# Expert stage of a graph network: both up matrices as one, in three column groups of three-term split products

**Trace summary.** One profiled execution on the slowest core, in us unless ns is written; L12 is line 12 of the kernel. 1 busy time (PEld: TensorE's weight loads), 2 busy tenths in 40 slices (PEclk: granted clock), 3 DMA queues, 4 the chain that ended last, 5 costly groups with the idle time before them and its releaser, 6 DMA issues. The chain is left out here.

```text
span 4343.2 us, 62800 instructions
## 1 busy us (share of the span) xinstructions
PE 3816.4 (88%) x19319; PEld 3089.7 (71%) x19320; DVE 2419.7 (56%) x4813; ACT 1344.3 (31%) x3443; POOL 754.2 (17%) x611
## 2 busy tenths in 40 slices
PE   2888778999999999999995899688999997099995
PEld 1444437989989899898994788457888886066663
DVE  7766475565555655556554655546777764322223
ACT  0123221121121211212111544337888861011110
POOL 0000000000000000000000200007888850401110
PEclk9999999999999999999997999899999997599998
DMA  3123213322222222222220211013333324100102
GB/s 109 26 58 71 63 45 96 86 70 86 87 74 86 71 86 86 74 86 74 83 84 2 81 30 29 27 37 91 93 93 93 94 68 155 70 28 30 33 30 101
DMA packets 318712, 302.40 MB, mean 70 GB/s; under 512 B 108504, under 2 KB 294045, under 8 KB 317807
## 3 DMA queue, kind: packets, MB, share of 16 engines
q1 hardware_dynamic: 258437, 226.34, 18.1%
q0 software_dynamic: 56288, 65.77, 5.5%
q10 hardware_dynamic: 3722, 6.88, 0.5%
HBM read 244.73 MB, written 53.75 MB: 69 GB/s over the span
## 5 line engine op out<-in xcount | busy, mean ns | idle before, releaser
L950 PE MATMUL bank<-a_wide,parts 128*128 128x448 f32 x4200 | 872.3, 367 | 0.0
L950 PEld LDWEIGHTS bank<-a_wide,parts 128*128 128x128 f32 x4200 | 785.6, 188 | 77.9 <-issue 10.7
L2083 POOL DMA_INDIRECT rows<-h_dram,src_t x400 | 494.7, 1237 | 123.3 <-DVE prod L2272 84.0
L2199 ACT ACTIVATE hot<-eq,ea 125x80 f32<-125x80 f32 x1600 | 413.3, 351 | 0.0
L910 POOL TENSOR_TENSOR nf_g<-nf,nf_g 128x896 fp32r<-128x896 f32 x42 | 94.7, 2255 | 1624.2 <-ACT nf_g L1110 1624.2
L1018 DVE CAST a_wide<-a_cols 128x2240 fp32r<-128x2240 bf16 x210 | 274.3, 1323 | 141.4 <-PE bank L950 141.4
L959 PE MATMUL bank<-nf_g,whh 128*128 128x448 f32 x1512 | 338.8, 368 | 0.0
L959 PE MATMUL bank<-msg,wc 128*128 128x448 f32 x1512 | 338.0, 368 | 0.0
L2125 PEld LDWEIGHTS bank<-prod,hot 125*80 125x80 f32 x2400 | 295.0, 150 | 54.0 <-issue 0.7
L748 DVE TENSOR_SCALAR hot_at<-iota_at,edge_at,tile_at 125x1000 f16 x516 | 256.5, 545 | 130.8 <-PE bank L784 84.3
L2125 PE MATMUL bank<-prod,hot 125*80 125x128 f32 x2400 | 328.3, 273 | 0.0
(11 more groups left out here) (373 smaller groups left out, 5381.0 us busy)
## 6 DMA issues: line engine op xcount, KB each, us to landing
a_cols<-a_dram SPq DMA_DIRECT2D x210, 560.0 KB, 4.0
a_dram<-a_cols SPq DMA_DIRECT2D x16, 1250.0 KB, 8.0
w<-in_w SPq DMA_DIRECT2D x4, 2728.0 KB
deg_bc<-deg_dram SPq DMA_DIRECT2D x42, 224.0 KB, 3.1
gate_bc<-gate_dram SPq DMA_DIRECT2D x42, 224.0 KB, 3.2
x_b<-x_slots SPq DMA_DIRECT2D x56, 132.0 KB, 2.1
x_slots<-no_rows SPq DMA_DIRECT2D x1, 7168.0 KB
rows<-h_dram,src_t POOLq DMA_INDIRECT x400, 4.2
```

What stands on the lines that cost most here:

```text
L950: ins = nc.tensor.matmul(p_msg[f][:, 0:GW], parts[:, m, c * HB + k, f * 128:(f + 1) * 128], a_wide[u % 2][:, k, :], start=(c == 0 and k == ...
L2083: nc.gpsimd.indirect_dma_start(out=rows[n % ITC][:, :], out_offset=None, in_=h_dram, in_offset=bass.IndirectOffsetOnAxis(ap=src_t[:, n:n + ...
L2199: ins = nc.scalar.activation(hot[:, q % 2, j, m, :], eq[:, q % 2, j, :], ACT.Copy, scale=ea4[:, q * UC + j, m:m + 1])
```

**Old kernel.**

| | us |
|---|---|
| time, median of 3 runs (lowest, highest) | 4363.91 (4361.63, 4370.13) |
| profiled execution, its own time | 4344.95 |
| its span | 4343.2 |
| TensorE busy (share of the span) | 3816.4 (88%) |
| VectorE busy | 2419.7 (56%) |
| ScalarE busy | 1344.3 (31%) |
| first and last matmul of `up` begin, from the start of the span | 3793.4 and 4289.3 |

**Computes.**

```python
E, C, H = 8, 256, 682
xn = _layernorm(x)                           # 3125 x 256
probs = softmax(router(xn)); topk_probs, topk_idx = top_k(probs, 2)
h1 = einsum('nc,ehc->neh', flat, w1)
h3 = einsum('nc,ehc->neh', flat, w3)
h = silu(h1) * h3
y = einsum('neh,ech->nec', h, w2)
out = x + einsum('ne,nec->nc', gates, y)     # gates: the two probabilities, normalised
```

**Modification.** The up matrices `w1` and `w3` of an expert now lie side by side as one matrix of 1364 columns, which is worked on in three groups of 456, 456 and 452 columns. `up` computes each group as a three-term product of values in type F32R (fp32r in the profile): x and w are each split into a high part (the value converted to F32R) and a low part (the value less the high part), and the products high x high, high x low and low x high are summed. The low x low term is left out. For x the two parts are made from PSUM once per block. The parts of the weights are made anew for each block from the float32 weights in SBUF: ScalarE writes the high part, VectorE the low part, three times per block, into a single pair of buffers that `up` of the block before must have released. The register of the expert's number is now read by ScalarE and VectorE too, and TensorE needs it for `down` alone. The transposes of the rows of block n+1 stand ahead of `down` of block n-1 instead of behind it.

```diff
--- before.py
+++ after.py
@@ -184,7 +184,7 @@
             slot_i = sb(ctx, "slot_i", [RT, NT, TOP], I32)
             expert_i = sb(ctx, "expert_i", [1, NBLK], I32)
             with ExitStack() as ctx_w:
-                w13 = sb(ctx_w, "w13", [128, E1, 2, KD, HID1])
+                w13 = sb(ctx_w, "w13", [128, E1, KD, 2 * HID1])
                 w2 = sb(ctx_w, "w2", [128, E1, len(HCH), D])
                 w_in = nc.alloc_semaphore(name="e_w_in")
                 with ExitStack() as ctx_xt:
@@ -2332,7 +2332,7 @@
     for m, name in enumerate(("w1_1", "w3_1")):
         for k in range(KD):
             if first <= n < past:
-                sp.dma_start(w13[:, :, m, k, :], A[name][:, k * 128:(k + 1) * 128, :].rearrange("e p n -> p e n")).then_inc(w_in, 16)
+                sp.dma_start(w13[:, :, k, m * HID1:(m + 1) * HID1], A[name][:, k * 128:(k + 1) * 128, :].rearrange("e p n -> p e n")).then_inc(w_in, 16)
             n += 1
     for h, (o, sz) in enumerate(HCH):
         if first <= n < past:
@@ -2482,25 +2482,29 @@
 
 def expert_swiglu(nc, sems, sb, bank, ident, expert_i, x_slots, y_rows, w13, w2, w_in):
 
-    (x_in_0, x_in_1, x_in_2, x_in_3, xt_mm, xt_done, id_done, h1_mm, h3_mm, s_done, g_done, gt_mm, gt_done, y_mm, y_done,
+    (x_in_0, x_in_1, x_in_2, x_in_3, xt_mm, x_high, x_low, id_done, w_high, w_low, up_mm, s_done, g_done, gt_mm, gt_done, y_mm, y_done,
      y_out_0, y_out_1, y_out_2, y_out_3, passed) = sems(*(
-        "e_" + s for s in "x_in_0 x_in_1 x_in_2 x_in_3 xt_mm xt id h1_mm h3_mm s g gt_mm gt y_mm y "
+        "e_" + s for s in "x_in_0 x_in_1 x_in_2 x_in_3 xt_mm x_high x_low id w_high w_low up_mm s g gt_mm gt y_mm y "
                           "y_out_gathered_0 y_out_gathered_1 y_out_gathered_2 y_out_gathered_3 passed".split()))
     x_in, y_out = (x_in_0, x_in_1, x_in_2, x_in_3), (y_out_0, y_out_1, y_out_2, y_out_3)
     NH = len(HCH)
-    HH = HID1 // 2
+    UP = 3
+    UW = -(-HID1 // UP) * 2
+    cuts = [slice(i * UW, min(i * UW + UW, 2 * HID1)) for i in range(UP)]
+    G0 = 2 * UW - HID1
     IN_0 = 4
     RING = 4
     with ExitStack() as ctx:
         x_b = sb(ctx, "x_b", [128, RING, XW])
-        x_t = sb(ctx, "x_t", [128, 2, KD, 128])
-        s_b = sb(ctx, "s_b", [128, 2, HH])
+        x_t = [sb(ctx, f"x_t{m}", [128, 2, KD, 128], F32R) for m in range(PARTS)]
+        w_up = [sb(ctx, f"w_up{m}", [128, KD, 2 * HID1], F32R) for m in range(PARTS)]
+        s_b = sb(ctx, "s_b", [128, HID1])
         g_b = sb(ctx, "g_b", [128, HID1])
         g_t = sb(ctx, "g_t", [128, NH, 128])
         y_b = sb(ctx, "y_b", [128, RING, D])
         id_i = sb(ctx, "id_i", [128, NBLK], I32)
         w_s = sb(ctx, "w_s", [128, NBLK])
-        p_x, p_h1, p_h3, p_g, p_y = bank[0], bank[1:3], bank[3:5], bank[5:7], bank[7]
+        p_x, p_h, p_g, p_y = bank[0], bank[1:4], bank[4:6], bank[6]
         with nc.Block() as block:
             @block.sync
             def _(sp):
@@ -2533,22 +2537,21 @@
 
                 def turn_x(n):
                     pe.wait_ge(x_in[n % RING], START + n // RING * 16 + 16)
-                    pe.wait_ge(xt_done, START + n)
+                    pe.wait_ge(x_low, START + n)
                     for k in range(KD):
                         ins = nc.tensor.transpose(p_x[:, k * 128:(k + 1) * 128], x_b[:, n % RING, k * 128:(k + 1) * 128], ident[:, :])
                     ins.then_inc(xt_mm, 1)
 
                 def up(n):
-                    e = expert(n)
-                    wait_alone(pe, xt_done, n + 1, passed)
-                    wait_alone(pe, g_done, n * 2, passed)
-                    for half in range(2):
-                        for m, (p, done) in enumerate(((p_h1, h1_mm), (p_h3, h3_mm))):
-                            for k in range(KD):
-                                ins = nc.tensor.matmul(p[half][:, 0:HH], x_t[:, n % 2, k, :],
-                                                       w13[:, bass.ds(e, 1), m, k, half * HH:(half + 1) * HH]
-                                                       .rearrange("p o n -> p (o n)"), start=(k == 0), stop=(k == KD - 1))
-                            ins.then_inc(done, 1)
+                    pe.wait_ge(x_low, START + n + 1)
+                    for i, cut in enumerate(cuts):
+                        pe.wait_ge(g_done, START + n * 2)
+                        pe.wait_ge(w_low, START + n * UP + i + 1)
+                        terms = [(x, w, k) for x, w in ((0, 0), (0, 1), (1, 0)) for k in range(KD)]
+                        for c, (x, w, k) in enumerate(terms):
+                            ins = nc.tensor.matmul(p_h[i][:, 0:cut.stop - cut.start], x_t[x][:, n % 2, k, :], w_up[w][:, k, cut],
+                                                   start=(c == 0), stop=(c == len(terms) - 1))
+                        ins.then_inc(up_mm, 1)
 
                 def turn_g(n):
                     pe.wait_ge(g_done, START + n * 2 + 2)
@@ -2568,73 +2571,127 @@
                                                start=(h == 0), stop=(h == NH - 1))
                     ins.then_inc(y_mm, 1)
                 fetch(0)
-                fetch(1)
                 turn_x(0)
+                up(0)
                 turn_x(1)
-                pe.wait_ge(w_in, EXPERT_LOADS * 16)
-                up(0)
                 turn_g(0)
                 for n in range(1, NBLK):
                     up(n)
+                    if n + 1 < NBLK:
+                        turn_x(n + 1)
                     down(n - 1)
-                    if n + 1 < NBLK:
-                        fetch(n + 1)
-                        turn_x(n + 1)
+                    fetch(n)
                     turn_g(n)
                 down(NBLK - 1)
 
             @block.scalar
             def _(act):
-                for n in range(NBLK):
-                    for half in range(2):
-                        act.wait_ge(h1_mm, START + n * 2 + half + 1)
-                        act.wait_ge(g_done, START + n * 2 + half - 1)
-                        nc.scalar.activation(s_b[:, half, :], p_h1[half][:, 0:HH], ACT.Silu).then_inc(s_done, 1)
+                at = [act.alloc_register(f"e_at{b}_act") for b in range(2)]
+
+                def fetch(n):
+
+                    act.reg_load(at[n % 2], expert_i[0:1, n:n + 1])
+
+                def copy_x(n):
+                    act.wait_ge(xt_mm, START + n + 1)
+                    act.wait_ge(up_mm, START + (n - 1) * UP)
+                    nc.scalar.activation(x_t[0][:, n % 2, :, :], p_x[:, 0:D].rearrange("p (k c) -> p k c", k=KD), ACT.Copy)\
+                      .then_inc(x_high, 1)
+
+                def split(n, i):
+                    e = act.snap(at[n % 2], min_val=0, max_val=E1 - 1)
+                    act.wait_ge(up_mm, START + (n - 1) * UP + i + 1)
+                    act.wait_ge(w_low, START + (n - 1) * UP + i + 1)
+                    nc.scalar.activation(w_up[0][:, :, cuts[i]], w13[:, bass.ds(e, 1), :, cuts[i]].rearrange("p o k n -> p (o k) n"),
+                                         ACT.Copy).then_inc(w_high, 1)
+
+                def silu(n, i):
+                    act.wait_ge(up_mm, START + n * UP + i + 1)
+                    act.wait_ge(g_done, START + n * 2)
+                    cut = slice(i * UW, min(i * UW + UW, HID1))
+                    nc.scalar.activation(s_b[:, cut], p_h[i][:, 0:cut.stop - cut.start], ACT.Silu).then_inc(s_done, 1)
+
+                def turned(n):
                     act.wait_ge(gt_mm, START + n * 2 + 1)
                     act.wait_ge(y_mm, START + n)
                     nc.scalar.activation(g_t[:, 0:IN_0, :], p_g[0][:, 0:IN_0 * 128].rearrange("p (h c) -> p h c", c=128), ACT.Copy)\
                       .then_inc(gt_done, 1)
+                fetch(0)
+                copy_x(0)
+                act.wait_ge(w_in, EXPERT_LOADS * 16)
+                for i in range(UP):
+                    split(0, i)
+                for n in range(NBLK):
+                    if n + 1 < NBLK:
+                        fetch(n + 1)
+                    silu(n, 0)
+                    if n + 1 < NBLK:
+                        split(n + 1, 0)
+                    silu(n, 1)
+                    if n + 1 < NBLK:
+                        split(n + 1, 1)
+                        copy_x(n + 1)
+                        split(n + 1, 2)
+                    turned(n)
 
             @block.vector
             def _(dve):
+                at = [dve.alloc_register(f"e_at{b}_dve") for b in range(2)]
+
+                def fetch(n):
+
+                    dve.reg_load(at[n % 2], expert_i[0:1, n:n + 1])
+
                 def copy_x(n):
-                    dve.wait_ge(xt_mm, START + n + 1)
-                    dve.wait_ge(h3_mm, START + n * 2 - 2)
-                    nc.vector.tensor_copy(x_t[:, n % 2, :, :], p_x[:, 0:D].rearrange("p (k c) -> p k c", k=KD)).then_inc(xt_done, 1)
-                    dve.wait_ge(x_in[n % RING], START + n // RING * 16 + 16)
+                    dve.wait_ge(x_high, START + n + 1)
```

(43 more changed lines are left out.)

**Estimate beforehand.** TensorE was taken to bound the expert stage. From 4363.9 us, 36 came off for up and 3 for issue time, and 2 were added for the first block: 4327 us, range 4309 to 4346.

**After the run.** Faster: a run takes 1.8% less time than it did.

| | before | after |
|---|---|---|
| time, median us | 4366.11 (4361.63 to 4370.13) | 4288.76 (4286.12 to 4292.27) |
| ratio, 95% interval | | 0.9824 (0.9807 to 0.9841) |
| span of the profiled execution, us | 4343.2 | 4287.0 |
| from the first issue of x_b to the end of the last output of the stage, us | 508.4 | 431.4 |
| one block, from up to up, us | 8.93 | 7.51 |

The medians are of four executions of each kernel; three of the four of the kernel before are those of the table ahead of the prediction. The kernel is 77.35 us faster, twice what was forecast. The two spans differ by 56.2 us only: the unchanged part ahead of the stage took 22.0 us longer in the profiled execution of after (the first x_b issue stands at 3811.47, against 3789.46).

A forecast was written before the change was run, and what follows sets the result against it.

The forecast's parts named there:

- The bound: Expert stage: TensorE sets the pace, busy 193.55 us in 200; splits on the other engines stay off the path.
- VectorE was forecast at 6.2 us a block: VectorE in the expert stage: 2.4 us a block now plus three splits of 1.26 us each, against a block of about 8.2.
- ScalarE was forecast at 4.8: ScalarE in the expert stage: 1.5 us a block now plus three splits of 0.96 us each, against a block of about 8.2.
- The strongest case for slower: Single weight buffer: chain silu, high part, low part, product outlasts TensorE's block; VectorE paces at about 9.2 us, 4380 us; slower 0.07.
- Each group's low part: Weight splits: by queue order each low part is ready 1 to 3 us before TensorE wants it.
- The step that was mis-sized: up: Up products on TensorE: 4.41 us falls to 3.77, 18 instructions at 0.209 us; 0.64 us less a block, 36 us over 56.
- The step that failed: the order: Row transposes ahead of down on TensorE: the prediction names no gain and has no term for this.
- the 0.54 us of issue time ahead of up: TensorE's queue before up: may shrink as up's address no longer comes from a register; 0.05 us a block, 3 us counted.
- The first block: Start of the expert stage: weights must be split before the first products, giving back about 2 us.

**Why the prediction had the right sign and half of the size.**

**Main cause.** The gain is 77.35 us (4366.11 to 4288.76), or 1.41 us in each of 56 blocks (8.93 to 7.51). It comes from two things that add up, each shown by a kernel that has only one of them:

- The arithmetic. With the changed kernel's up products put back to float32 and nothing else, the block took 8.39 us in place of 7.51: 0.88 us a block, 49 us. Of that 0.79 us lie inside up and 0.08 ahead of it; what makes the 0.08 was not tested.
- The order. With the float32 kernel of before, but the rows of the next block transposed ahead of the down product on TensorE and copied ahead of the output on VectorE, the block fell from 8.93 to 8.40 us: 0.53 us a block or 30 us, 27.0 us measured on the whole program (4371.22 to 4344.23, interval of the ratio 0.9919 to 0.9952).

The length of the stage alone, from its first issue of x_b to the end of its last output, agrees: 508.4 us before, 478.8 with both orders changed, 480.0 for the changed kernel in float32, 431.4 for the change.

**The bound was right.** The forecast said that TensorE sets the pace and the splits stay hidden. VectorE was forecast at 6.2 us a block and had 5.2, as one of its splits took 1.11 us and not 1.26. ScalarE was forecast at 4.8 and had 4.4; the terms that were named for it, 1.5 and three times 0.96, add up to 4.4 too, and the 0.4 more had no term. With each split cut to 8 columns in place of some 456, the time stayed (ratio 0.9817 to the kernel before, against 0.9824 for the change as it is), though VectorE's busy time in 200 us fell from 137.75 to 74.00. The strongest case for slower, a chain over the single weight buffer that makes VectorE the pace, did not come: the low part of a block's last group starts at 4056.89 and takes 1.09 us, and TensorE needs it only for the last third of an up that starts at 4057.98. Each group's low part was ready 2.6 to 3.3 us before the group's first matmul, where 1 to 3 had been forecast.

**The step that was mis-sized: up.** The forecast took 4.41 us for up, from the start of its first weight load to the start of the first weight load of down, and 3.77 us for the new one, a gain of 0.64. The new size was good, 3.79 us, though in part by luck: of the 18 instructions, taken at 0.209 us each, 17 took 0.206 us in the mean and the first took 0.293. The old size was not good. Weights are loaded ahead while the last products still run, so the start of down's first load stands 0.28 us ahead of down's first matmul, and at most 0.01 us separates the two at the start of up. From matmul to matmul, up had taken 4.69 us, which was to be read in the same timeline. The gain in up was 0.90 us, 0.79 us of it the arithmetic and 0.1 us the order: with both orders changed in the float32 kernel, up went from 4.69 to 4.59 us.

**The step that failed: the order.** The transposes of the rows had a new place, ahead of down, and the forecast had no term for it; measured, the order is worth 0.53 us a block. The forecast tied the 0.54 us of issue time ahead of up to the register, and let 0.05 us of it go. Measured, 0.46 us went between the transposes of the product and up (1.09 to 0.63 us), 0.38 of it by the order and 0.08 with the arithmetic. The profile names that time "issue" because the last thing that happened was work in TensorE's own queue, but that work stood behind a wait for x_t: the rows were transposed last but one in the block, VectorE copied them until 4051.98, and then the end of that wait, a second wait and the register work followed in turn, so that up began at 4052.42. With the copy made earlier that queue work ran 2 us ahead and cost nothing, though it was all still there. With a fixed address and ordinary waits in the kernel of before, and x_t still late, 0.38 us of the 0.53 came back (block 8.55 us), and up then started 0.05 us behind the copy. So even in the old order the register and the waits were worth more than the 0.05 us; the register without the waits was not measured. The gain by taking this queue work out and the gain by the order do not add up, as they empty the same gap: the changed kernel in float32, which has neither the register nor separate waits ahead of up, took 8.39 us a block, and the kernel before with both orders changed, which has both, 8.40. The two separate waits, put back into the changed kernel, left the block at 7.51 us.

**It takes both queues.** With TensorE's order changed alone the kernel became slower (ratio 1.0029, block 9.15 us): VectorE's copy still stood behind an output that waits for the down product, so x_t came as late after down as before, and the transposes, moved ahead of down, added their 0.22 us. The change moved both.

**The first block.** The forecast took off 2 us for splitting the first weights. From the stage's first issue of x_b to its first up matmul the kernel before took 3.9 us (3789.46 to 3793.39) and the changed one 5.4 us (3811.47 to 3816.89), so it was 1.5 us. The first block itself was then 0.8 us shorter (8.93 to 8.12), and at the first up matmul of the second block 0.7 us were left of the loss (12.9 and 13.5 us).

The forecast sum was 36 + 3 - 2 = 37 us. With the sizes as measured it is 49 for the arithmetic (0.88 x 56), 30 for the order (0.53 x 56) and 1.5 off for the start, 77.5 us.

**What to carry to other kernels.**

Before an idle time called issue is put down to the instructions that fill it, look for the last wait in that queue and when it was released. Here the work behind a late wait was paid with 0.38 us a block, and the same work behind an early one cost nothing. So an operand that another engine must copy should be made a whole product earlier, in the queues of both engines. Size a group of matmuls from its first matmul to the next group's first matmul; the starts of weight loads run ahead and here made the old group 0.28 us too short. A float32 product bound by TensorE can be bought down with three fp32r products (0.79 us of 4.58 in up here), if the other engines have the time for the splits.

**What the runs showed of the hardware.**

- A float32 matmul stands as two instructions, and each advanced by 0.286 to 0.290 us for 341 columns and by 0.382 us for 456 (4.58 us for 12), at the full granted clock, which is 2.4 GHz: two columns' time for each column and 2 ns more. The Trainium skill ("FP8 and Floating Point Precision", TensorE Precision Notes) gives four passes through the array for true float32; the trace agrees, as two instructions at two columns' time for each column come to four.
- An fp32r instruction of 452 or 456 columns advanced by 0.199 to 0.212 us, 0.206 in the mean, except the first of up with 0.293 (3.79 us for 18), where 456 columns at 2.4 GHz are 0.190 us. The Trainium skill ("TensorE: Matmul & The Clock Gate", Wait — 56ns, not 53.3ns?) has one column a cycle and about 2.5 ns more from one matmul to the next at the full clock, by which I estimate 0.1925 us. Here each took some 13 ns longer than that, and the measurement decides. What takes them was not tested, nor what makes the first step of up longer. For one set of 456 columns it leaves three fp32r instructions of 0.206 us against two float32 instructions of 0.382.
- A separate semaphore wait in TensorE's queue held the next instruction for 0.15 us, and a register instruction for about 0.1 us. In the kernel before they lengthened the block; with x_t early they ran more than 2 us ahead of up, and it was 0.38 us shorter there.
- Where the float32 up began right behind the late copy of x_t, it took 0.1 us more (4.69 in place of 4.59), with the register and without it: the second matmul of up then began 0.39 us behind the first, in place of 0.29. Why was not tested.
